# A gated recurrent layer on one core: features numbered in contiguous runs of 128 per partition group instead of every fourth

## The edit

The features are numbered anew, the same ones in each partition group. Before, feature 4c + m was column c of chunk m. Now feature 128q + 32m + c is column 32q + c of chunk m, so that within group q the chunk m is a run of 32 neighbours. Transposes, the residual add and the splits then walk unit-stride runs of 32 (or of 128 where TensorE turns the first tile). The rows of the weights are loaded in four transfers, one for each group, with pieces of one row instead of four; W_h's transfers are issued by ScalarE's queue instead of SyncE's; each split of a weight's columns is cut into quarters of its own, in the order of the groups; and the biases are loaded as rows, turned on VectorE and copied to their columns. The number of products and their shapes stay as they were.

```diff
@@ -195,17 +197,22 @@
 
         def load_rows(eng, dst, w, semaphore):
 
-            eng.dma_start(dst, w.rearrange("(p j) f -> p j f", j=K)).then_inc(semaphore, 16)
-
-        def half(w, w_in, n):
-
-            return in_order(w)[:, :, :, n * P // 2:(n + 1) * P // 2], loaded(w_in)[:, :, :, n * P // 2:(n + 1) * P // 2]
-
-        def in_order(w):
-            return w[:, :, :].rearrange("p k (m c) -> p k m c", m=K)
-
-        def loaded(w_in):
-            return w_in.rearrange("p k (c m) -> p k m c", m=K)
+            rows = w.rearrange("(q j r) f -> q r j f", q=NQ, j=K)
+            for q in range(NQ):
+                eng.dma_start(dst[q * Q:(q + 1) * Q, :, :], rows[q]).then_inc(semaphore, 16)
+
+        def in_order(w, q):
+
+            return w[:, :, :].rearrange("p k (m q c) -> p k m q c", m=K, q=NQ)[:, :, :, q, :]
+
+        def loaded(w_in, q):
+            return w_in.rearrange("p k (q m c) -> p k m q c", m=K, q=NQ)[:, :, :, q, :]
+
+        FAST, SLOW, ALL = (0, 1), (2, 3), (0, 1, 2, 3)
+
+        def feats(m):
+
+            return slice(m * Q, (m + 1) * Q)
 
         def spread(eng, copy, t):
 
@@ -229,8 +236,6 @@
                 sp.dma_start(x_tok[:, s, :], x_v[:, s, :]).then_inc(x0_loaded[s], 16)
             load_rows(sp, wz_in[:, :, 0:DF], w_zf, w_loaded["zf"])
             load_rows(sp, wz_in[:, :, DF:D], w_zs, w_loaded["zs"])
-            load_rows(sp, wh_in[:, :, 0:DF], w_hf, w_loaded["hf"])
-            load_rows(sp, wh_in[:, :, DF:D], w_hs, w_loaded["hs"])
             sp.wait_ge(xn_ready, G)
             sp.dma_start(x_tok[:, :, :], x_v[:, SB:2 * SB, :]).then_inc(x_loaded, 16)
             load_rows(sp, w1_in, w_s1, w_loaded["w1"])
@@ -284,9 +289,11 @@
                                base=0, pattern=[[-1, P]], channel_multiplier=1).then_inc(ident_ready, 1)
 
 
-            for col, b, row in ((0, b_zf, 0), (0, b_zs, P // 2), (K, b_hf, 0), (K, b_hs, P // 2), (2 * K, b_g, 0)):
-                pool.dma_start(bias[row:row + b.shape[0] // K, col:col + K],
-                              b.rearrange("(p m) -> p m", m=K)).then_inc(bias_loaded, 16)
+            pool.memset(bias_rows[:, :, :], 0.0).then_inc(bias_zeroed, 1)
+            pool.wait_ge(bias_zeroed, 1)
+            for part, b, row in ((0, b_zf, 0), (0, b_zs, 8), (0, b_hf, 16), (0, b_hs, 24), (1, b_g, 0)):
+                n = b.shape[0] // Q
+                pool.dma_start(bias_rows[row:row + n, part, :], b.rearrange("(n c) -> n c", c=Q)).then_inc(bias_loaded, 16)
 
             def inverse_std(t):
                 pool.wait_ge(var_eps_ready, t + SB)
@@ -295,30 +302,41 @@
             def split_lo(n, lo, full, hi):
                 pool.wait_ge(w_hi[n], 1)
                 pool.tensor_tensor(lo, full, hi.bitcast(F32), ALU.subtract).then_inc(w_ready[n], 1)
+
+            def split_lo_quarters(n, lo, full, hi, quarters):
+                for i, q in enumerate(quarters):
+                    pool.wait_ge(w_hi[n], i + 1)
+                    pool.tensor_tensor(in_order(lo, q), loaded(full, q), in_order(hi, q).bitcast(F32),
+                                       ALU.subtract).then_inc(w_ready[n], 1)
 
             pool.wait_ge(const_ready, 2)
             for s in range(SB):
                 pool.wait_ge(var_eps_ready, s + 1)
                 pool.tensor_tensor(mean_rstd[:, s, 1:2], var_eps[:, s:s + 1], minus_half[:, s:s + 1],
                                    ALU.pow).then_inc(rstd_ready, 1)
-            split_lo("zf", *half(wz_lo, wz_in, 0), half(wz_hi, wz_in, 0)[0])
-            split_lo("hf", *half(wh_lo, wh_in, 0), half(wh_hi, wh_in, 0)[0])
+            split_lo_quarters("zf", wz_lo, wz_in, wz_hi, FAST)
+            split_lo_quarters("hf", wh_lo, wh_in, wh_hi, FAST)
             inverse_std(1)
             pool.wait_ge(w_hi["w1"], 1)
             pool.tensor_tensor(w1_lo[:, :, F:F + NE], wr_in[:, :, :], w1_hi[:, :, F:F + NE].bitcast(F32),
                                ALU.subtract).then_inc(w_ready["w1"], 1)
             split_lo("w1", w1_lo[:, :, 0:F], w1_in[:, :, :], w1_hi[:, :, 0:F])
-            split_lo("g", in_order(wg_lo), loaded(wg_in), in_order(wg_hi))
-            split_lo("w2", in_order(w2_lo), loaded(w2_in), in_order(w2_hi))
+            split_lo_quarters("g", wg_lo, wg_in, wg_hi, ALL)
+            split_lo_quarters("w2", w2_lo, w2_in, w2_hi, ALL)
             with pool.Fori(2, NT) as t:
                 inverse_std(t)
 
         @block.scalar
         def _(act):
             act.preload_act_table(ACT.Sigmoid)
-            def split_hi(n, hi, full, loads=1):
+            def split_hi(n, hi, full, loads):
                 act.wait_ge(w_loaded[n], 16 * loads)
                 act.activation(hi, full, ACT.Copy).then_inc(w_hi[n], 1)
+
+            def split_hi_quarters(n, hi, full, quarters, loads=NQ):
+                act.wait_ge(w_loaded[n], 16 * loads)
+                for q in quarters:
+                    act.activation(in_order(hi, q), loaded(full, q), ACT.Copy).then_inc(w_hi[n], 1)
 
             def xT_hi_part(t, k):
                 act.wait_ge(xT_ready, K * t + k + 1)
@@ -329,14 +347,16 @@
                 act.wait_ge(turned, KF * t + f + 1)
                 act.activation(hidT_hi[:, f, :], tp[f][:, :], ACT.Copy).then_inc(turned_hi, 1)
 
-            split_hi("zf", *half(wz_hi, wz_in, 0))
-            split_hi("zs", *half(wz_hi, wz_in, 1))
+            load_rows(act, wh_in[:, :, 0:DF], w_hf, w_loaded["hf"])
+            load_rows(act, wh_in[:, :, DF:D], w_hs, w_loaded["hs"])
+            split_hi_quarters("zf", wz_hi, wz_in, FAST)
+            split_hi_quarters("zs", wz_hi, wz_in, SLOW)
             xT_hi_part(0, 0)
             xT_hi_part(0, 1)
-            split_hi("hf", *half(wh_hi, wh_in, 0))
+            split_hi_quarters("hf", wh_hi, wh_in, FAST)
             xT_hi_part(0, 2)
             xT_hi_part(0, 3)
-            split_hi("hs", *half(wh_hi, wh_in, 1))
+            split_hi_quarters("hs", wh_hi, wh_in, SLOW)
 
             def one_tile(t, parity, last=False):
 
...
@@ -429,7 +449,7 @@
                 dve.wait_ge(xn_ready, G * t + G)
                 reached(dve, xT_lo_ready, K * t - K + j + 1)
                 dve.transpose(xT[:, j, :].rearrange("p (g r) -> p g r", r=Q),
-                              xn[:, :, j::K]).then_inc(xT_ready, 1)
+                              xn[:, :, feats(j)]).then_inc(xT_ready, 1)
 
             def xT_lo_part(t, k):
                 dve.wait_ge(xT_hi_ready, K * t + k + 1)
@@ -505,13 +525,13 @@
                     if m == 0:
                         reached(dve, y_stored, 16 * NQ * t)
                     dve.wait_ge(sum_ready, K * t + m + 1)
-                    dve.transpose(y[:, :, m::K], gate[:, m, :].rearrange("p (g r) -> p g r", r=Q)).then_inc(y_turned, 1)
+                    dve.transpose(y[:, :, feats(m)], gate[:, m, :].rearrange("p (g r) -> p g r", r=Q)).then_inc(y_turned, 1)
 
                 def plus_x(m):
                     if first and m == 0:
                         dve.wait_ge(xq_loaded[0], 16 * NQ)
                     dve.wait_ge(y_turned, K * t + m + 1)
-                    dve.tensor_tensor(y[:, :, m::K], y[:, :, m::K], x_q[:, parity, :, m::K], ALU.add).then_inc(y_ready, 1)
+                    dve.tensor_tensor(y[:, :, feats(m)], y[:, :, feats(m)], x_q[:, parity, :, feats(m)], ALU.add).then_inc(y_ready, 1)
 
                 def next_x(turns, split):
                     if not last:
@@ -544,9 +564,11 @@
                 turn_y(3)
                 plus_x(3)
 
-            def split_lo(n, lo, full, hi):
-                dve.wait_ge(w_hi[n], 1)
-                dve.tensor_tensor(lo, full, hi.bitcast(F32), ALU.subtract).then_inc(w_ready[n], 1)
+            def split_lo_quarters(n, lo, full, hi, quarters):
+                for i, q in enumerate(quarters):
+                    dve.wait_ge(w_hi[n], i + 1)
+                    dve.tensor_tensor(in_order(lo, q), loaded(full, q), in_order(hi, q).bitcast(F32),
+                                      ALU.subtract).then_inc(w_ready[n], 1)
 
 
             for s in range(SB):
@@ -558,14 +580,23 @@
                 dve.tensor_scalar(var_eps[:, s:s + 1], mean_rstd[:, s, 1:2], EPS, None, ALU.add).then_inc(var_eps_ready, 1)
             for s in range(SB):
                 dve.wait_ge(rstd_ready, s + 1)
-                dve.tensor_scalar(xn_tok[:, s, :], x_tok[:, s, :], mean_rstd[:, s, 0:1], mean_rstd[:, s, 1:2],
+                dve.tensor_scalar(xn_tok[:, s, :].rearrange("p (k q c) -> p q k c", k=K, q=NQ),
+                                  x_tok[:, s, :].rearrange("p (q k c) -> p q k c", k=K, q=NQ),
+                                  mean_rstd[:, s, 0:1], mean_rstd[:, s, 1:2],
                                   ALU.subtract, ALU.mult).then_inc(xn_ready, G // SB)
             keep_mean_rstd(0)
-            split_lo("zs", *half(wz_lo, wz_in, 1), half(wz_hi, wz_in, 1)[0])
+            split_lo_quarters("zs", wz_lo, wz_in, wz_hi, SLOW)
             for k in range(K):
                 xT_lo_part(0, k)
```

(27 more changed lines are left out.)

## What the kernel has to compute

```python
x = L0_attn_x                                   # (1, 8192, 512) float32
xn = _layernorm(x, axis=-1)
z_fast = sigmoid(xn @ W_zf + b_zf); h_tilde_fast = xn @ W_hf + b_hf      # 256 features
h_fast = scan over tokens: h = (1 - z) * h + z * h_tilde
# the same with W_zs, b_zs, W_hs, b_hs for the other 256 features: h_slow
h = concatenate([h_fast, h_slow], axis=-1)
gate = sigmoid(h @ W_g + b_g)
out_shared = square(relu(xn @ Ws1)) @ Ws2
prob = trunc(softmax of the two best of xn @ Wr)  # 0, unless a token's second expert underflows
out = x + gate * h + out_shared + sum over experts of prob * expert(xn)
```

## Where the time went without the edit

| | |
|---|---|
| time, median of 3 executions | 774.07 us (773.11 to 774.87) |
| span of the profiled execution | 772.0 us |
| TensorE (PE) busy | 750.2 us, 97% |
| VectorE (DVE) busy | 643.9 us, 83% |
| ScalarE (ACT) busy | 301.3 us, 39% |
| GpSimd (POOL) busy | 40.5 us, 5% |
| PE waits in the first tile: for `xT_lo`, for `h_lo` | 3.9 us, 3.0 us |
| PE waits at the end for the count of routed tokens (`n_ones`) | 5.5 us, up to 764.90 us |
| ACT split of 128x1024 `w1` (unit stride) / `wz` (stride of four) | 1057 ns / 2138 ns |
| DMA rate in the first fortieth of the span | 313 GB/s |

### Its profile

One profiled execution on the slowest core, in us unless ns is written; L12 is line 12 of the kernel. 1 busy time (PEld: TensorE's weight loads), 2 busy tenths in 40 slices (PEclk: granted clock), 3 DMA queues, 4 the chain that ended last, 5 costly groups with the idle time before them and its releaser, 6 DMA issues.

```text
span 772.0 us, 11336 instructions
## 1 busy us (share of the span) xinstructions
PE 750.2 (97%) x3648; PEld 622.1 (81%) x3648; DVE 643.9 (83%) x1227; ACT 301.3 (39%) x667; POOL 40.5 (5%) x38
## 2 busy tenths in 40 slices
PE   6989999999999999999999999999999999999993
PEld 6777888888888888888888888888888888888882
DVE  6698798997979889798897979899797998979646
ACT  5742534324343342534324243432435334253231
POOL 6520000000000000000000000000000000000000
PEclk9989999999999999999999999999999999999998
DMA  9800605114060320506023060511406032040202
GB/s 313 178 1 0 164 1 124 42 40 123 0 163 0 96 67 12 151 0 163 0 62 101 0 163 0 119 44 32 131 0 163 0 85 78 7 102 0 54 1 56
DMA packets 79071, 54.75 MB, mean 71 GB/s; under 512 B 2768, under 2 KB 70352, under 8 KB 78928
## 3 DMA queue, kind: packets, MB, share of 16 engines
q1 hardware_dynamic: 78896, 54.55, 27.4%
q0 software_dynamic: 160, 0.01, 0.0%
HBM read 37.77 MB, written 16.78 MB: 71 GB/s over the span
## 4 chain that ended last, share of the span: by engine, by line
PE 94%; DVE 3%; DMA 1%; ACT 1%; issue 0%; SPq 0%; DVEq 0%
PE pj L631 92%; PE tp L642 2%; DMA wz_in<-in_L_attn_W_zf_dram 1%; ACT wz_hi L321 1%; DVE xn L424 1%; DVE y L508 0%; DVE y L514 0%; DVE mean_rstd_all L414 0%; DVE wz_lo L549 0%; DVE h L468 0%; DVE gate L502 0%; SPq L229 0%; DVE gate L497 0%; ACT gate L375 0%; DVE h_lo L446 0%
## 5 line engine op out<-in xcount | busy, mean ns | idle before, releaser
L349 ACT ACTIVATE z<-pj,bias 128x512 f32<-128x512 f32 x64 | 44.1, 689 | 170.9 <-PE pj L631 168.2
L457 DVE SCALAR_TENSOR_TENSOR zh<-pj,bias,z 128x512 f32<-128x512 f32 x64 | 47.9, 748 | 71.1 <-PE pj L631 60.8
L631 PE MATMUL pj<-h_hi,wg_hi 128*128 128x512 f32 x256 | 103.5, 404 | 3.4 <-DVE h_lo L446 3.0
L375 ACT ACTIVATE gate<-pj,bias 128x512 f32<-128x512 f32 x64 | 44.0, 688 | 160.8 <-PE pj L631 160.8
L631 PE MATMUL pj<-xT_hi,wz_hi 128*128 128x512 f32 x256 | 101.4, 396 | 3.9 <-DVE xT_lo L436 3.9
L631 PE MATMUL pj<-h_hi,wg_lo 128*128 128x512 f32 x256 | 101.6, 397 | 0.0
L631 PE MATMUL pj<-h_lo,wg_hi 128*128 128x512 f32 x256 | 101.6, 397 | 0.0
L631 PE MATMUL pj<-xT_lo,wz_hi 128*128 128x512 f32 x256 | 101.6, 397 | 0.0
L631 PE MATMUL pj<-xT_hi,wz_lo 128*128 128x512 f32 x256 | 101.4, 396 | 0.0
L631 PE MATMUL pj<-xT_hi,wh_hi 128*128 128x512 f32 x256 | 101.0, 395 | 0.1
L631 PE MATMUL pj<-xT_lo,wh_hi 128*128 128x512 f32 x256 | 100.9, 394 | 0.0
(11 more groups left out here) (88 smaller groups left out, 1350.5 us busy)
## 6 DMA issues: line engine op xcount, KB each, us to landing
x_q<-in_L_attn_x_dram SPq DMA_DIRECT2D x64, 256.0 KB, 5.0
out_dram<-y SPq DMA_DIRECT2D x64, 256.0 KB, 4.5
x_tok<-in_L_attn_x_dram SPq DMA_DIRECT2D x15, 1024.0 KB, 7.5
x_tok<-in_L_attn_x_dram SPq DMA_DIRECT2D x4, 256.0 KB, 3.6
gate<-in_L_attn_W_g_dram SPq DMA_DIRECT2D x1, 1024.0 KB, 8.0
wz_in<-in_L_attn_W_zf_dram SPq DMA_DIRECT2D x1, 512.0 KB, 5.5
wz_in<-in_L_attn_W_zs_dram SPq DMA_DIRECT2D x1, 512.0 KB, 6.7
y<-in_L_attn_W_hf_dram SPq DMA_DIRECT2D x1, 512.0 KB, 7.5
```

The costliest lines, as they stand in the source:

```text
L349: act.activation(z[:, c % 2, :], u[:, :], ACT.Sigmoid, bias=bias[:, c:c + 1]).then_inc(z_a_ready, 1)
L375: act.activation(gate[:, m, :], pj_bank(GATE[m])[:, :], ACT.Sigmoid, bias=bias[:, 2 * K + m:2 * K + m + 1]).then_inc(gate_ready, 1)
L457: dve.scalar_tensor_tensor(zh[:, c % 2, :], pj_bank(Z_H + 2 * c + 1)[:, :], bias[:, K + c:K + c + 1], z[:, c % 2, :], ALU.add, ALU.mult).t ...
L631: mm = pe.matmul(dst, st, mv, start=(i == 0 and j == 0), stop=end)
```

## On the chip

Run time stayed within half a per cent, down by 0.23%.

The changed kernel takes 771.78 us (769.62 to 772.70, 20 runs) against 773.42 us (771.50 to 775.15, 20 runs) for the kernel before: a ratio of 0.9977, with a 95% interval of 0.9968 to 0.9985. It is 1.6 us faster, and the time lies within the range that was given, though 1.7 us above the time that was forecast.

The account below looks back on a forecast made before the run. TensorE, busy 97% of the span, was taken to bound the kernel, with gains only at the ends: 774.07 - 2.0 (start) - 2.0 (end) = 770.1 us, 8 times in 10 between 767.5 and 773.3 us.

Parts of the forecast that it names:

- The middle: Fourteen middle tiles: TensorE waits for nothing the change speeds up, so about 26 us less VectorE add time gains nothing.
- The end: Behind TensorE's last product: VectorE's 1.2 us backlog goes and two adds save 0.4 us each, 2.0 us.
- the backlog: At the kernel's end: VectorE reaches the last sum late; shorter adds of 0.7 us remove this, 1.2 us.
- The start: First weights' landing to first product: splits save 3 us, loads land 1 to 2 us later, 1.5 us net.
- the way to the other side: At the start: short pieces and competing queue delay x and W_z by some 6 us; 776 us, slower given 0.08.
- The first tile: TensorE's only idle time ahead of its gate products, 3.4 us; a shorter wait there gains a further half us.

## Review

### Why the prediction was right in its direction, and where its sum failed

**The cause.** The changed kernel is 1.6 us faster (ratio 0.9977, 0.9968 to 0.9985) because VectorE is done 2.2 us sooner after TensorE's last product. With the last tile's output transposes and residual adds alone put back on strides of four elements, the gain was gone: 774.47 us, a ratio of 1.0005 (0.9995 to 1.0015), and TensorE's wait behind its last product was 5.5 us again instead of 3.3 us. The start of the kernel added a loss of 3.2 us up to the first product with W_h, of which the first tile won back 2.6 us.

**The middle: right.** It was forecast that VectorE's relief is idle time in the tiles between. VectorE's busy time fell by 69.5 us, from 643.9 to 574.4 us, and TensorE takes 45.92 us for each tile before and after. The adds, 1087 ns each before, were put at about 684 ns and took 674 ns; the transposes were given 0 to 0.4 us each and won 0.39 us (1097 to 707 ns, 1092 to 698 ns). The Trainium skill, page "SBUF — State Buffer", section "Door 1", says that successive accesses in one 16-byte line run at full rate and each move to a new line costs. A step of four float32 elements is a new line at each element; by that rule, the trace agrees, the add at that step took 1.6 times as long (1087 against 674 ns).

**The end: right.** 2.0 us were forecast: VectorE would no longer come to the last sum 1.2 us late, and two adds behind it would save 0.4 us each. VectorE now takes up the sum as TensorE ends, and 2.2 us were won: 1.1 us from the backlog, 0.4 us from each of the two adds, and 0.3 us from the transpose between them, which the sum had left out.

**The start: wrong, and this is the step that failed.** The loads were allowed to land 1 to 2 us later, against 3 us from the faster splits, 1.5 us net. From the first split to the first product the kernel did win 2.58 us (7.68 us before, 5.10 us after). The mis-sized term is the landing: W_zf came 5.06 us later, at 13.26 us instead of 8.20 us. So the way to the other side that the prediction had named, loads delayed by more than the splits save, is what happened at the start. Two runs divide the delay. The new loads alone, four transfers of 32 partitions for each weight with pieces of one row, put into the kernel before on its one queue, moved the landing to 10.23 us, 2.03 us later, and the time to 775.39 us (ratio 1.0030, 1.0016 to 1.0043). Whether that is the later issue of the fourth transfer (about 1.4 us) or the lower rate (225 instead of 320 GB/s from 5 to 10 us), and what in the new transfers makes the rate lower, their number, their 32 partitions or the shorter pieces, stays open. W_h's loads put back on SyncE's queue behind W_z in the changed kernel moved the landing from 13.26 to 10.27 us, and the time to 767.37 us (ratio 0.9913, 0.9889 to 0.9938). So 3 us of the landing are the second queue: W_h's transfers, which nobody needs yet, are issued from 0.76 us on, ahead of W_zf's at 2.63 us, and are served beside those of x and W_z. W_zf's transfers then took 7.4 to 9.1 us from issue to landing, against 4.6 to 6.2 us with W_h behind them. The DMA engines were busy throughout from 5 to 10 us in both, so nothing was idle for a second queue to fill. The Trainium skill, page "DMA: Bandwidth & Descriptors", section "Rules for kernel authors", says that spreading transfers over several issuing engines adds no bandwidth, since they run on the same 16 DMA engines and interleave; the trace agrees nearly, with 255, 242 and 237 GB/s from 5 to 10 us in three kernels on two queues and 233 GB/s with the same four transfers on one, and the last part of x was taken up by VectorE at 8.85 us instead of 7.93 us.

**The clock: not forecast.** The first product's twelve matmuls, about 0.23 us apart at full clock, stood about 0.43 us apart in the changed kernel. Its granted clock was 0.66 on average from 15 to 25 us, where the kernel before had 0.83. The product therefore took 5.25 us from its start to that of the next, against 4.55 us before. That brings the loss at the start to 3.18 us: 5.06 less 2.58 plus 0.70. With W_h's loads back on SyncE's queue the clock was full in the whole first tile, and the kernel gained 4.4 us, not only the 3 us of the landing.

**The first tile: half a microsecond was forecast, and 2.6 us came.** TensorE's waits for VectorE in the first tile, for the scan's input `zh` and for the low part of h (`h_lo`), fell from 0.44 and 2.96 us to none and 2.08 us, 1.3 us, and some 0.25 us more fell away with the restart behind the first of them; the other 1.0 us came from a shorter stretch at half clock after them. The late start did not shorten the waits: with the new loads alone the waits were 0.43 and 2.96 us. Nor did ScalarE's shorter split of W_g, which stands ahead of the third chunk's z: done twice, it made that z 2.44 us later, and the wait only 0.3 us longer. What fits the traces, without being shown, is GpSimd's W_2 split. It no longer waits 0.72 us for ScalarE and ends 1.1 us sooner after the first z, and in quarters it no longer holds VectorE's copy in one piece (2.83 us before, 0.65 us after, though the scan ahead of the copy grew from 1.21 to 2.32 us). No run isolated these two.

**The sum.** Forecast were 2.0 us from the start and 2.0 us from the end, 4.0 us; measured were a loss of 0.6 us up to TensorE's last product and a gain of 2.2 us behind it, 1.6 us. The direction and the range held because the end was sized from rows and outweighed the start, and in part by luck: of the 2.6 us that the first tile won back, 2.1 us were not forecast, and 1.0 us of the 2.6 came from the clock. Without those 2.1 us the kernel would by this account have taken about 773.9 us, above the range and no faster than before. The forecast time was also added up from 774.07 us, the median of three executions, where twenty gave 773.42 us.

### What to carry to other kernels

An engine beside a saturated one is worth shortening only where the saturated one waits for it: here, of 69.5 us of VectorE time, the work in fifteen tiles showed no gain, and the last tile 2.2 us, behind the last product. At a start that is bound by loads, the order of the transfers is part of the critical path: keep what is needed later on the same queue behind what is needed first, since the second queue took its share at once here and cost 3 us of landing. A layout that needs each weight in four transfers of 32 partitions and shorter pieces has its price at the start: 2.0 us of landing and 1.5 us of time here.

### What the runs showed of the hardware

- The time of the start depends on TensorE's clock as well as on the waits. In the changed kernel's profile the granted clock was 0.66 from 15 to 25 us and 0.83 from 50 to 60 us; the kernel with W_h on one queue had 1.00 in both, although TensorE waited 2.6, 2.7, 1.2 and 2.3 us in its first 51 us. The new loads alone, in the kernel before, gave 0.52 from 15 to 20 us, but 1.00 from 50 to 60 us in spite of the same 2.96 us wait. Which wait lets the clock fall could not be read from these runs.
- W_zf's first split started at 13.26, 14.39 and 14.91 us in three kernels with the same loads on two queues, and at 10.23 and 10.27 us in two with the four transfers on one queue. Each is one execution, so that two queues make the landing vary more is a guess.
- A 128x8 copy of VectorE beside a 3.69 us split of GpSimd took 2.83 us and ended with it; beside the same split in four pieces it took 0.65 us, while the scan ahead of it took 2.32 instead of 1.21 us.
- VectorE's transpose follows the stride as the add does: 1097 ns with an output step of four float32 elements, 707 ns with runs of 32.
